# Self-attention operands as two fp32r parts instead of three bf16 parts, with the products on alternating row groups

**Profile.** One profiled execution on the slowest core, in us unless ns is written; L12 is line 12 of the kernel. 1 busy time (PEld: TensorE's weight loads), 2 busy tenths in 40 slices (PEclk: granted clock), 3 DMA queues, 4 the chain that ended last, 5 costly groups with the idle time before them and its releaser, 6 DMA issues. The chain is left out here.

```text
span 2709.7 us, 68709 instructions
## 1 busy us (share of the span) xinstructions
PE 2161.8 (80%) x20724; PEld 1680.0 (62%) x20980; DVE 2024.9 (75%) x4150; ACT 1544.7 (57%) x1851; POOL 667.8 (25%) x1028
## 2 busy tenths in 40 slices
PE   5474788888878888888888888888867899797994
PEld 3242666666656666666666666666645677697993
DVE  6473788888877888888888888878887777654564
ACT  3244666666666666666666666666623566443551
POOL 3344212221222212121212121212010100247034
PEclk8786999999999999999999999999978999878997
DMA  5968999999999999999999999999920300115454
GB/s 183 172 175 279 351 354 352 355 353 362 351 349 346 350 354 354 363 360 356 353 364 352 362 355 360 350 353 352 352 73 35 123 1 0 48 57 166 128 168 134
DMA packets 247602, 718.33 MB, mean 265 GB/s; under 512 B 36859, under 2 KB 95727, under 8 KB 247279
## 3 DMA queue, kind: packets, MB, share of 16 engines
q1 hardware_dynamic: 214639, 641.91, 65.7%
q0 software_dynamic: 32896, 75.56, 11.1%
HBM read 360.29 MB, written 357.04 MB: 265 GB/s over the span
## 5 line engine op out<-in xcount | busy, mean ns | idle before, releaser
L615 ACT ACTIVATE ub<-pu 128x1152 f32<-128x1152 f32 x512 | 578.9, 1131 | 508.4 <-DMA ring<-ub 455.9
L639 DVE CUSTOM_DVE_ANT_0 sc<-pa,bd 128x1024 f32<-128x1024 f32 x512 | 626.6, 1224 | 294.6 <-PE pa L532 267.5
L630 DVE COPY pt<-pp 128x512 f32<-128x512 f32 x1024 | 659.2, 683 | 25.2 <-PE pp L543 21.1
L602 ACT ACTIVATE sc<-sc,mn 128x1024 f32<-128x1024 f32 x512 | 586.3, 1145 | 129.8 <-DVE mn L639 125.5
L543 PE MATMUL pp<-ident_sb,sc 128*128 128x128 f32 x4096 | 579.4, 286 | 17.6 <-issue 17.1
L543 PEld LDWEIGHTS pp<-ident_sb,sc 128*128 128x128 f32 x4096 | 454.6, 145 | 126.4 <-issue 125.0
L523 PE MATMUL pu<-rp,qv 128*128 (+2 forms) x1920 | 361.8, 308 | 144.1 <-ACT ub L615 122.6
L559 PE MATMUL po<-pt,vh 128*32 128x128 f32 x8192 | 335.5, 282 | 153.5 <-DVE on L658 117.6
L523 PEld LDWEIGHTS pu<-rp,qv 128*128 (+1 forms) x1920 | 177.7, 101 | 243.1 <-issue 174.5
L559 PEld LDWEIGHTS po<-pt,vh 128*32 128x32 f32 x8192 | 197.1, 110 | 184.8 <-issue 122.8
L466 POOL DMA_DIRECT2D kk<-qsplit x256 | 129.1, 505 | 710.8 <-PE pa L532 681.4
(11 more groups left out here) (208 smaller groups left out, 2888.3 us busy)
## 6 DMA issues: line engine op xcount, KB each, us to landing
ring<-ub SPq DMA_DIRECT2D x512, 576.0 KB, 5.2
bd<-ring SPq DMA_DIRECT2D x512, 512.0 KB, 6.2
qsplit<-parts SPq DMA_DIRECT2D x48, 384.0 KB, 3.9
qv<-qsplit POOLq DMA_DIRECT2D x256, 64.0 KB, 5.5
kk<-qsplit POOLq DMA_DIRECT2D x256, 64.0 KB, 5.8
qu<-qsplit POOLq DMA_DIRECT2D x256, 64.0 KB, 6.6
xsort<-zeros SPq DMA_DIRECT2D x16, 624.0 KB, 6.8
sorted_x<-xsort SPq DMA_DIRECT2D x78, 128.0 KB, 2.7
```

The source lines that it names most:

```text
L602: nc.scalar.activation(sc[:, it % 4, :], sc[:, it % 4, :], ACT.Exp, scale=-1.0, bias=mn[:, it % 4:it % 4 + 1]).then_inc(s_exp, 1)
L615: nc.scalar.activation(ub[:, it % 2, :].rearrange("p (c n) -> p c n", c=3), pu[:, :, 0:UB], ACT.Copy).then_inc(s_ub, 1)
L630: nc.vector.tensor_copy(pt[:, it % 2, c * 512:(c + 1) * 512], pp[:, c, :]).then_inc(s_pt, 1)
L639: nc.vector.tensor_tensor_reduce(out=sc[:, it % 4, :], in0=pa[:, :], in1=bd[:, it % 4, :], scale=1.0, scalar=3e38, op0=ALU.add, op1=ALU.mi ...
```

**Old kernel.**

| | before |
|---|---|
| median of 3 runs | 2713.04 us (2709.67 to 2713.83) |
| profiled execution: time / span | 2711.36 us / 2709.7 us |
| TensorE matmul (PE) busy | 2161.8 us, 80% |
| VectorE (DVE) busy | 2024.9 us, 75% |
| ScalarE (ACT) busy | 1544.7 us, 57% |
| GpSimd (POOL) busy | 667.8 us, 25% |
| moved by DMA | 718.33 MB, mean 265 GB/s |
| mean granted TensorE clock | 0.929 of full speed |

**Reference program.**

```python
q = (w @ Wq.T).reshape(B, Lq, H, d_head).transpose(0, 2, 1, 3)
k = (w @ Wk.T).reshape(B, Lq, H, d_head).transpose(0, 2, 1, 3)
v = (w @ Wv.T).reshape(B, Lq, H, d_head).transpose(0, 2, 1, 3)
rp = (r @ Wr.T).reshape(2 * Lq - 1, H, d_head).transpose(1, 0, 2)
AC = jnp.einsum('bhid,bhjd->bhij', q + u_bias[None, :, None, :], k)
BD = jnp.einsum('bhid,hjd->bhij', q + v_bias[None, :, None, :], rp)
BD = _rel_shift(BD)
attn = jax.nn.softmax((AC + BD) * scale, axis=-1)
out = jnp.einsum('bhij,bhjd->bhid', attn, v)
```

**Patch.** Each operand is now two fp32r parts (a high part and the rest) and a score is three products of parts, on 48 rows instead of 128. The position products use rows 0 to 47 and the content products rows 64 to 111, and their pieces are issued in turn. Heads become the outer loop and sequences the inner one; the loads follow each head, and the position rows are loaded head by head during attention instead of once during the projections. `ub` has four buffers instead of two. In the projections ScalarE writes the high part straight from PSUM and VectorE the rest; GpSimd's part of the work, the table `full` and the PE/ACT/DVE loops in lagged slots go away, and the tiles `xhat` and `xT` get memory of their own.

```diff
-TERMS = [(0, 0), (0, 1), (0, 2), (1, 0), (1, 1), (1, 2), (2, 0), (2, 1)]
+TERMS = [(0, 0), (0, 1), (1, 0)]
...
-        full = sb("full", [P, FSLOTS, BLK], fp32)
-        rest = sb("rest", [P, FSLOTS, BLK], fp32)
-        parts = sb("parts", [P, SLOTS, 3, BLK], bf16)
+        parts = sb("parts", [P, SLOTS, 2, BLK], fp32r)
...
-                def third(count, slot, fslot):
-                    pool.wait_ge(s_mid, count)
-                    nc.gpsimd.tensor_tensor(parts[:, slot, 2, :], rest[:, fslot, :], parts[:, slot, 1, :],
-                                            ALU.subtract).then_inc(s_lo, 1)
...
-                            pool.dma_start(t.rp[n * DH:(n + 1) * DH, :, :],
-                                           d["rsplit"][TERMS[n][1], :, :].rearrange("(h e) n -> e h n", e=DH)
-                                           ).then_inc(t.s_rp, 16)
...
+                transposes(0)
+                for k in range(NBLK):
+                    pe.wait_ge(s_xT, k + 1)
+                    for u in range(UPB):
+                        project(k, u)
+                    if k + 1 < NBLK:
+                        transposes(k + 1)
+                    for pair in range(2):
+                        values(k, pair)
...
+                def high(k, j):
+                    bank, operand, chunk = CUTS[j]
+                    n = RU + k * CPB + j
+                    slot_free(n)
+                    act.wait_ge(s_unit, RU + k * UPB + bank + 1)
+                    if operand == KK:
+                        nc.scalar.activation(parts[:, n % SLOTS, 0, :], pU[:, bank, :], ACT.Copy).then_inc(s_hi, 1)
                     else:
...
+                        nc.scalar.activation(parts[:, n % SLOTS, 0, :], pU[:, bank, :], ACT.Identity,
+                                             bias=uvs[:, operand, chunk:chunk + 1]).then_inc(s_hi, 1)
...
+                    high_part = parts[:, n % SLOTS, 0, :].bitcast(fp32)
+                    if operand == KK:
+                        nc.vector.tensor_tensor(parts[:, n % SLOTS, 1, :], pU[:, bank, :], high_part,
+                                                ALU.subtract).then_inc(s_lo, 1)
...
-        qv = sb("qv", [P, 4, QW], bf16)
-        qu = sb("qu", [P, 4, L], bf16)
-        kk = sb("kk", [P, 4, L], bf16)
-        ub = sb("ub", [P, 2, UW], fp32)
+        NS = len(TERMS)
+        KR = NS * DH
+        HALF = P // 2
+        qv = sb("qv", [KR, 2, QW], fp32r)
+        rp = sb("rp", [KR, 2, RW], fp32r)
+        qu = sb("qu", [HALF + KR, 2, L], fp32r)
+        kk = sb("kk", [HALF + KR, 2, L], fp32r)
+        ub = sb("ub", [P, 4, UW], fp32)
...
+                def load_positions(h, half):
                     for g, term in enumerate(TERMS):
...
+                        pool.dma_start(rp[g * DH:(g + 1) * DH, half, :].bitcast(fp32),
+                                       d["rsplit"][term[1], bass.ds(h * DH, DH), :]).then_inc(s_rp, 16)
+
+                def load(dst, row, operand, side, head, s):
+                    h, b = head
+                    for g, term in enumerate(TERMS):
+                        pool.dma_start(dst[row + g * DH:row + (g + 1) * DH, b % 2, 0:L].bitcast(fp32),
+                                       d["qsplit"][operand, term[side], bass.ds(h * DH, DH), b * L:(b + 1) * L]).then_inc(s, 16)
...
+                def products(head, previous, it, ahead, main):
+
+                    if ahead:
+                        if later(number(head), it, 1):
+                            pe.wait_ge(s_ub, number(head) * TPB + it)
+                            pe.sem_inc(s_taken, 1)
+                    if main:
+                        if later(number(previous), it, 1):
+                            pe.wait_ge(s_sc, number(previous) * TPB + it)
+                            pe.sem_inc(s_taken, 1)
+                    edge = it * P + P
                     cuts = sorted({0, UB, 2 * UB, UW, edge})
...
+                    pieces = list(zip(cuts, cuts[1:]))
+                    for i, (a, b) in enumerate(pieces):
+                        if ahead:
+                            last = unshifted(head, it, edge, a, b)
+                            if i == len(pieces) - 1:
+                                last.then_inc(s_u, 1)
+                        if main and i < 2:
+                            last = scores(previous, it, i)
+                            if i == 1:
+                                last.then_inc(s_ac, 1)
...
-                            if it >= 2 or main:
-                                act.wait_ge(s_wr[(it - 2) % TPB], (m + (1 if it >= 2 else 0)) * 16)
-                            nc.scalar.activation(ub[:, it % 2, :].rearrange("p (c n) -> p c n", c=3),
+                            if it >= 4 or main:
+                                act.wait_ge(s_wr[(it - 4) % TPB], (m + (1 if it >= 4 else 0)) * 16)
+                            nc.scalar.activation(ub[:, it % 4, :].rearrange("p (c n) -> p c n", c=3),
                                                  pu[:, :, 0:UB], ACT.Copy).then_inc(s_ub, 1)
...
-    d["qsplit"] = nc.dram_tensor("qsplit", (3, 3, D, B * L), bf16, kind="Internal").ap()
-    d["rsplit"] = nc.dram_tensor("rsplit", (3, D, RW), bf16, kind="Internal").ap()
+    d["qsplit"] = nc.dram_tensor("qsplit", (3, 2, D, B * L), fp32, kind="Internal").ap()
+    d["rsplit"] = nc.dram_tensor("rsplit", (2, D, RW), fp32, kind="Internal").ap()
```

More of the change, by code:

```diff
@@ L5 @@
 fp32 = mybir.dt.float32
-bf16 = mybir.dt.bfloat16
 ALU = mybir.AluOpType
@@ L91, in build_projections @@
 def build_projections(nc, t, d):
+    fp32r = mybir.dt.float32r
     ctx = ExitStack()
@@ L154, in build_projections @@
         CPB = len(CUTS)
[L155 to L167, removed]
+        READ = [2, 4, 5, 6]
         with nc.Block() as block:
@@ L180, in _ @@
                 sp.dma_start(uvcol[:, :, :], d["uv"]).then_inc(s_uv, 16)
[L182 to L191, removed]
+                for n in range(RU):
+                    sp.wait_ge(s_lo, n + 1)
+                    sp.dma_start(d["rsplit"][:, (n % KC) * P:(n % KC + 1) * P,
+                                             (n // KC) * BLK:(n // KC + 1) * BLK].rearrange("s p n -> p s n"),
+                                 parts[:, n % SLOTS, :, :].bitcast(fp32)).then_inc(s_kept[n % SLOTS], 16)
+                for k in range(NBLK):
+                    for j, (_, operand, chunk) in enumerate(CUTS):
+                        n = RU + k * CPB + j
+                        sp.wait_ge(s_lo, n + 1)
                         sp.dma_start(d["qsplit"][operand, :, chunk * P:(chunk + 1) * P,
-                                                 bass.ds(token, BLK)].rearrange("s p n -> p s n"),
-                                     parts[:, (RU + u) % SLOTS, :, :]).then_inc(s_kept[(RU + u) % SLOTS], 16)
+                                                 k * BLK:(k + 1) * BLK].rearrange("s p n -> p s n"),
+                                     parts[:, n % SLOTS, :, :].bitcast(fp32)).then_inc(s_kept[n % SLOTS], 16)
                 for slot in range(SLOTS):
-                    sp.wait_ge(s_kept[slot], 16 * len([c for c in range(RU + GROUPS * GC) if c % SLOTS == slot]))
+                    sp.wait_ge(s_kept[slot], 16 * len([n for n in range(RU + NBLK * CPB) if n % SLOTS == slot]))
             @block.gpsimd
@@ L283, in _ @@
-                slots(pe, GROUPS, GC, WORK, slot)
+                transposes(0)
+                for k in range(NBLK):
+                    pe.wait_ge(s_xT, k + 1)
[5 more added lines that the diff above has]
+                        values(k, pair)
             @block.scalar
             def _(act):
[L287 to L297, removed]
-                    else:
-                        nc.scalar.activation(full[:, slot, :], pU[:, bank, :], ACT.Identity, scale=scale,
-                                             bias=bias).then_inc(s_full, 1)
@@ L302, in second @@
[L302 to L323, removed]
-                    if unit(WORK):
-                        g, u = unit(WORK)
-                        bank, operand, chunk = CUTS[u % CPB]
-                        bias = None if operand == KK else uvs[:, operand, chunk:chunk + 1]
-                        first(g, RU + u, (g * PAIR + u // CPB) * UPB + RU + bank + 1, bank,
-                              1.0 if operand == KK else -0.25, bias)
-                    if block_of(unit(COPY)):
-                        turned(*block_of(unit(COPY)))
-                    if unit(WORK + SECOND):
-                        g, u = unit(WORK + SECOND)
-                        second(g * GC + RU + u + 1, *ways(RU + u))
@@ L335, in _, with slot_free @@
-                slots(act, GROUPS, GC, WORK + SECOND, slot)
+                def slot_free(n):
+                    if n >= SLOTS:
+                        act.wait_ge(s_kept[n % SLOTS], 16 * (n // SLOTS))
+                for r in range(RU):
+                    slot_free(r)
+                    act.wait_ge(s_unit, r + 1)
```

(208 more changed lines are left out.)

109 lines of the change are left out of this document (40 added, 69 removed).

**After the run.** Slower: a run takes 2.0% more time than it did.

| | before | after |
|---|---|---|
| median of 4 runs | 2711.89 us (2709.67 to 2713.83) | 2770.82 us (2750.87 to 2777.47) |
| ratio after / before | | 1.0205, 95% interval 1.015 to 1.026 |
| profiled span | 2709.7 us | 2765.0 us |
| mean granted TensorE clock | 0.929 | 0.865 |

The kernel became 2% slower; faster was forecast. Two rows of TensorE's timeline bound attention after the change: its first product, and the first product of the stage behind it (start us, us, engine line op, names, shapes, idle before and its releaser).

A forecast was written before the change was run, and what follows sets the result against it. The prediction took the DMA engines to bound attention and no engine to be saturated in the projections. It summed 2713 - 35 (attention) - 50 (projections) = 2628 and said 2635 us, range 2540 to 2780.

The forecast's parts named there:

- the forecast's term for attention: Self-attention: smaller operand loads in longer rows shorten a step by 0.04 to 0.12 us, counted as 0.07, 35 us in all.
- That the DMA engines bound attention: Self-attention, 1738 us: the DMA engines bound the kernel at a share of 0.99, with TensorE busy for 1439.34 us.
- That four buffers of `ub` would only queue the same traffic deeper: Self-attention: four buffers remove ScalarE's wait for the ring write but only queue the same traffic deeper; no gain counted.
- The projections: Stage up to 247 us: shorter operation chain, no 8 MB position load, larger parts; a fifth less, 50 us.
- The danger named for the other side: Attention on TensorE: fp32r products do not overlap between row groups, 2.04 us a step, kernel near 2850 us; slower 0.25.

**Why the prediction of a faster kernel was wrong.**

**The main cause is the length of the attention loop, which the prediction did not price.** The step that failed is the forecast's term for attention: 35 us less, for the smaller loads alone, with nothing for the new loop. Attention grew by 134 us instead, from 1776 to 1910. The change makes heads the outer loop and writes the four sequences out inside it:

```diff
-            with eng.Fori(2, NH) as m:
-                step(m, True, True, True)
+            with eng.Fori(1, H) as h:
+                for b in range(B):
+                    step((h, b), True, True, True)
```

TensorE's loop so grew from one pair of sequence and head to four. A step (128 queries of a pair) has 31.75 matmuls and as many weight loads in the records, so a turn grew from 508 of them to 2032. At each turn TensorE waited 5.6 to 7.8 us for nothing but its own instructions, 14 times, with 2.36 MB on an instruction queue in 1500 us where there had been 0.02. Behind 13 of the 14 waits it ran at half clock (1.2 GHz of 2.4) for another 6.5 to 13 us. VectorE, ScalarE and the engine that issues the DMAs of the ring in device memory got the same longer loop. With the loops of these four at two pairs, and all else of the change kept, the kernel took 2640.7 us instead of 2770.8 us: 130 us, more than the whole loss of 59. The kernel before, with nothing but TensorE's loop stretched to four pairs, went from 2714.0 to 2840.6 us, in one run, and showed 14 such waits of 4.2 to 6.3 us. VectorE's loop had the same fault: with TensorE's alone cut the time was 2718.2 us, and VectorE waited 14 times, up to 5.3 us, with no releaser.

The Trainium skill, in "Runtime: NRT & Kernel Launch", section "Instruction fetch mechanics", says that each engine's instruction memory is a FIFO of 512 instructions, 2048 for TensorE, and: "A taken branch whose target isn't in the current 2-page window forces a DMA fetch of the target page before execution can continue". The trace agrees with the 2048 for TensorE: 2032 array instructions, with the waits and register operations between them, stalled at each turn, 1016 did not. If the window means two blocks of 256 instructions, the block size in the same section, it does not fit: 1016 would then have stalled too. The section gives 32 KiB for 512 instructions, 64 bytes each; by that the instructions of a TensorE turn of 119 us are, as an estimate, 2.36 MB x 119 / 1500 / 64 B = about 2900.

**That the DMA engines bound attention did not follow.** The prediction read this from their busy share of 0.99 at 352 GB/s. With the loops of two pairs, twelve transposes that nothing reads, put where TensorE idles at each change of pair (from one pair of sequence and head to the next), took the time from 2640.7 to 2571.5 us at the same traffic. From 250 to 1800 us the DMA rate rose from 350 to 363 GB/s, while the share went from 0.98 to 0.99. So a share near 1 did not tell whether the engines could move more. How much more is open: in the same stretch the kernel before moved 355 GB/s at a share of 1.00, the best 50 us reached 383 GB/s with the filler and 369 before, and the kernel before was not run with filler.

**That four buffers of `ub` would only queue the same traffic deeper was wrong, for the same reason.** ScalarE fills these buffers for the ring. With the loops of two pairs, two buffers instead of four cost 39 us (2679.7 against 2640.7), and from 250 to 1800 us ScalarE waited 348.5 us for ring writes, where four buffers left no such wait and the kernel before had 419.8 us.

**The gain forecast in attention, 35 us, did not come even without the long loops.** With the loops of two pairs attention took 1788 us (140.6 to 1928.3), against 1776 us before. Steps at full clock did get shorter, from 3.28 to 3.12 us on average (from one step's first content product to the next's), but from 250 to 1800 us the granted clock was 0.91 against 0.97. TensorE waits 1.6 to 2.0 us for VectorE at each change of pair. With the loops of two pairs half clock followed 43 of 63 such waits, for 3.4 to 10.2 us; the eight transposes of a step then took up to 1.97 us instead of 1.09. The filler brought the clock to 0.96 and 69 us. In the kernel before, with waits as long, half clock followed 25 of 63, for 3.4 us each; why fewer and shorter is open.

**The projections were under-sized.** Fifty us were forecast, and 79 came: attention's first product moved from 220.1 to 140.7 us. How much of this is the shorter chain of operations and how much the position load that left the stage was not tried.

**The danger named for the other side did not occur.** The forecast's slower case was that fp32r products in separate row groups run one after another, and so cost TensorE 2.04 us a step. They start together, and a step's products end within 0.82 us on average at full clock, where bf16 took 1.12 us. (The forecast had 1.16 us for bf16, from rows that list 744 of the 1024 content products.) The Trainium skill says in "TensorE: Matmul & The Clock Gate", section "Why this matters for your kernels", that matmuls on 32 rows each in distinct row groups run concurrently, with starts at most 4 ns apart; the trace agrees for 48 rows in each half of the array: at full clock the first pieces of a step start 3 to 4 ns apart.

That loops of two pairs took 2640.7 us, close to the 2635 us forecast, is luck and no proof of the forecast: two terms were off in opposite directions, 29 us in the projections and about 46 us in attention.

**What to carry to other kernels.**

Before a loop body is written out several times, count the instructions of each engine per turn, and look in the trace for waits without a releaser that come at the period of the loop, beside bytes on an instruction queue; an engine's wait can hide another's, so cut the loops of all engines. A DMA share near 1 does not by itself show a bound: here the rate rose by 4% at nearly the same share once an idle of TensorE was filled.

**What the runs showed of the hardware.**

- A loop turn that has to fetch its instructions made TensorE wait 5.6 to 7.8 us in the changed kernel, and in 13 of 14 cases it then ran 6.5 to 13 us at 1.2 GHz. In the kernel before, stretched to the same length, the waits were 4.2 to 6.3 us, and the whole cost was near 9 us a turn (127 us for 14 turns, one run).
- At a DMA share of 0.98 to 1.03 the same 16 engines moved 350 GB/s over 1550 us and 412 GB/s over single stretches of 10 us.
- After TensorE idles of 1.6 to 2.0 us at changes of pair the granted clock fell to 1.2 GHz in 43 of 63 cases with the loops of two pairs, for 3.4 to 10.2 us, and in 25 of 63 in the kernel before. Twelve transposes that nothing reads, in place of the idle, were worth 69 us in 2641.
